# Staggering the last couple of graphs in a graph-convolution phase: even graph first, its routing and scatters beside the odd graph's last layer

### What does this kernel compute?

```python
x = x + gcn(layernorm(x), adj)     # relu(adj@(x@W1)+b1), relu(adj@(h@W2)+b2), adj@(h@W3)+b3
x = x + moe(layernorm(x))          # logits = x@Wr.T + br; softmax; top 2 of 8 experts;
                                   # gelu(x@W1[e]+b1[e])@W2[e]+b2[e], weighted by the two probabilities
x = x + attention(layernorm(x), adj)
x = x + moe64(layernorm(x))
```

### What does the change do?

In the last couple alone, TensorE does the odd graph's second layer in two halves, and the even graph's last product by W3 and its output layer run between them; then come the odd graph's product by W3, the even graph's transposition for the router, the odd graph's output layer and the even graph's logits. ScalarE and VectorE follow that order: VectorE normalises the even graph between the second half of the odd graph's layer two and its last low parts. Behind the couple, the even graph's count is taken before the odd graph's logits. The last scatters go graph by graph (even k = 0, even k = 1, odd k = 0, odd k = 1) rather than choice by choice. GpSimd's program for the couples is not touched: the scales of the last couple still come after all scatters of the couple before. Nothing is computed that was not computed before.

```diff
--- before.py
+++ after.py
@@ -316,7 +316,7 @@
                     ins = pool.tensor_tensor(x[:, g * T + t, :], x[:, g * T + t, :], bias3[:], ALU.add)
                 ins.then_inc(biased, 1)
 
-            def scatter(q, h, k):
+            def scatter(q, h, k, alone=False):
 
                 g = 2 * q + h
                 if k == 0:
@@ -324,7 +324,7 @@
                 else:
                     pool.wait_ge(scattered[h], 16 * (2 * T * q + T))
                 own_wait(pool, mark_pool)
-                at = 5 * q + 2 * k + h
+                at = 5 * q + (2 * h + k if alone else 2 * k + h)
                 pool.wait_ge(token_step, 5 * q + 1)
                 own_wait(pool, mark_pool)
                 pool.tensor_scalar(xn2[:, h, :, D].bitcast(U32), token[:], float(k * TOK + h * N), None, ALU.add)\
@@ -366,9 +366,9 @@
             couples(pool, NQ, couple)
             scale2(NQ - 1, 0)
             scale2(NQ - 1, 1)
-            for k in range(2):
-                for h in range(2):
-                    scatter(NQ - 1, h, k)
+            for h in range(2):
+                for k in range(2):
+                    scatter(NQ - 1, h, k, True)
             for h in range(2):
                 pool.wait_ge(scattered[h], 16 * 2 * T * NQ)
 
@@ -422,12 +422,12 @@
                     if t % 2:
                         mm.then_inc(done, 1)
 
-            def layer_two(q, h):
+            def layer_two(q, h, halves=range(KD)):
 
                 g = 2 * q + h
                 sh, sl = tokens(sumh, h), tokens(suml, h)
                 pe.wait_ge(sup1_lo, TB * g + TB)
-                for f in range(KD):
+                for f in halves:
                     col = slice(f * P, (f + 1) * P)
                     for t in range(T):
                         mm = exact(pe, p_feat[h][:, f, :], (sh[:, t, col], sl[:, t, col]),
@@ -494,18 +494,26 @@
                 layer_two(q, 0)
                 if not first:
                     route_counts(q - 1, 1)
-                layer_two(q, 1)
-                support(q, 0, 2, two_hi, two_lo, sup2_done)
-                support(q, 1, 2, two_hi, two_lo, sup2_done)
-                layer_out(q, 0)
-                layer_out(q, 1)
+                if last:
+                    layer_two(q, 1, [0])
+                    support(q, 0, 2, two_hi, two_lo, sup2_done)
+                    layer_out(q, 0)
+                    layer_two(q, 1, [1])
+                    support(q, 1, 2, two_hi, two_lo, sup2_done)
+                    route_turn(q, 0, False)
+                    layer_out(q, 1)
+                    route_logits(q, 0, False)
+                else:
+                    layer_two(q, 1)
+                    support(q, 0, 2, two_hi, two_lo, sup2_done)
+                    support(q, 1, 2, two_hi, two_lo, sup2_done)
+                    layer_out(q, 0)
+                    layer_out(q, 1)
 
             couples(pe, NQ, couple)
-            route_turn(NQ - 1, 0, False)
-            route_logits(NQ - 1, 0, False)
             route_turn(NQ - 1, 1, False)
+            route_counts(NQ - 1, 0)
             route_logits(NQ - 1, 1, False)
-            route_counts(NQ - 1, 0)
             route_counts(NQ - 1, 1)
 
         @block.scalar
@@ -532,9 +540,9 @@
                     act.wait_ge(mix_done, KD * g + f + 1)
                     act.activation(feats(sumh, h)[:, f, :], p_feat[h][:, f, :], ACT.Copy).then_inc(mix_hi, 1)
 
-            def evac_layer(q, h, layer, done, hi, ready):
-                g = 2 * q + h
-                for f in range(KD):
+            def evac_layer(q, h, layer, done, hi, ready, halves=range(KD)):
+                g = 2 * q + h
+                for f in halves:
                     act.wait_ge(done, KD * g + f + 1)
                     act.activation(feats(feath, h)[:, f, :], p_feat[h][:, f, :], ACT.Relu,
                                    bias=bias[:, layer, f:f + 1]).then_inc(hi, 1)
@@ -575,9 +583,13 @@
                 if not first:
                     exps(q - 1, 1)
                 evac_layer(q, 0, 1, two_done, two_hi, two_feat)
-                evac_layer(q, 1, 1, two_done, two_hi, two_feat)
-                evac_support(q, 0, sup2_done, sup2_hi)
-                if not last:
+                if last:
+                    evac_layer(q, 1, 1, two_done, two_hi, two_feat, [0])
+                    evac_support(q, 0, sup2_done, sup2_hi)
+                    evac_layer(q, 1, 1, two_done, two_hi, two_feat, [1])
+                else:
+                    evac_layer(q, 1, 1, two_done, two_hi, two_feat)
+                    evac_support(q, 0, sup2_done, sup2_hi)
                     split_x(q + 1, 0, False)
                 evac_support(q, 1, sup2_done, sup2_hi)
                 if not last:
@@ -592,8 +604,8 @@
             act.activation(wh[:], w[:], ACT.Copy).then_inc(w_split, 1)
             couples(act, NQ, couple)
             evac_router(NQ - 1, 0)
+            evac_router(NQ - 1, 1)
             exps(NQ - 1, 0)
-            evac_router(NQ - 1, 1)
             exps(NQ - 1, 1)
 
         @block.vector
@@ -628,9 +640,9 @@
                     low_part(dve, feats(suml, h)[:, f, :], p_feat[h][:, f, :], feats(sumh, h)[:, f, :])\
                         .then_inc(mix_lo, 1)
 
-            def split_layer(q, h, ready, lo):
-                g = 2 * q + h
-                for f in range(KD):
+            def split_layer(q, h, ready, lo, halves=range(KD)):
+                g = 2 * q + h
+                for f in halves:
                     dve.wait_ge(ready, KD * g + f + 1)
                     low_part(dve, feats(featl, h)[:, f, :], feat[:, h, f, :], feats(feath, h)[:, f, :]).then_inc(lo, 1)
 
@@ -748,18 +760,22 @@
                     route_rows(q - 1, 1)
                 if not last:
                     norm1_stats(q + 1, 1)
-                split_layer(q, 1, two_feat, two_lo)
-                if not last:
+                if last:
+                    split_layer(q, 1, two_feat, two_lo, [0])
+                    split_support(q, 0, sup2_hi, sup2_lo)
+                    residual_stats(q, 0)
+                    split_layer(q, 1, two_feat, two_lo, [1])
+                    norm2_apply(q, 0)
+                    split_support(q, 1, sup2_hi, sup2_lo)
+                else:
+                    split_layer(q, 1, two_feat, two_lo)
                     norm1_apply(q + 1, 0)
-                split_support(q, 0, sup2_hi, sup2_lo)
-                if not last:
+                    split_support(q, 0, sup2_hi, sup2_lo)
                     split_x(q + 1, 0)
                     norm1_apply(q + 1, 1)
-                split_support(q, 1, sup2_hi, sup2_lo)
-                if not last:
+                    split_support(q, 1, sup2_hi, sup2_lo)
                     split_x(q + 1, 1)
-                residual_stats(q, 0)
-                if not last:
+                    residual_stats(q, 0)
                     split_adj(q + 1, 0)
 
             dve.memset(member[:], 0.0).then_inc(init_dve, 1)
@@ -781,10 +797,11 @@
             dve.wait_ge(init_dve, 4)
             couples(dve, NQ, couple)
             residual_stats(NQ - 1, 1)
-            norm2_apply(NQ - 1, 0)
+            route_scores(NQ - 1, 0)
             norm2_apply(NQ - 1, 1)
             for h in range(2):
-                route_scores(NQ - 1, h)
+                if h:
+                    route_scores(NQ - 1, h)
                 route_choose(NQ - 1, h)
                 route_rows(NQ - 1, h)
```

### What did one profiled run look like?

One profiled execution on the slowest core, in us unless ns is written; L12 is line 12 of the kernel. 1 busy time (PEld: TensorE's weight loads), 2 busy tenths in 40 slices (PEclk: granted clock), 3 DMA queues, 4 the chain that ended last, 5 costly groups with the idle time before them and its releaser, 6 DMA issues. The chain is left out here.

```text
span 2362.9 us, 40142 instructions
## 1 busy us (share of the span) xinstructions
PE 2063.3 (87%) x12272; PEld 1519.9 (64%) x12272; DVE 1585.1 (67%) x3420; ACT 1215.7 (51%) x1745; POOL 1057.1 (45%) x1216
## 2 busy tenths in 40 slices
PE   7999999918999999959999999999999869999940
PEld 6998888817888888843444444444444448888840
DVE  6777777515666666636777777777777647767747
ACT  4444444305666666635555555555555427777730
POOL 2455555432333333333245544445552237777750
PEclk9999999958999999977999999999999879999975
DMA  7444444135555555523122122111121035655539
GB/s 272 149 165 164 172 175 155 37 125 164 170 177 182 181 176 176 155 94 107 54 77 70 59 97 71 54 56 55 57 73 39 3 98 180 190 168 188 185 135 362
DMA packets 136236, 311.14 MB, mean 132 GB/s; under 512 B 37164, under 2 KB 67985, under 8 KB 132080
## 3 DMA queue, kind: packets, MB, share of 16 engines
q1 hardware_dynamic: 104112, 268.01, 33.7%
q0 software_dynamic: 32064, 42.40, 5.3%
HBM read 203.93 MB, written 152.12 MB: 151 GB/s over the span
## 5 line engine op out<-in xcount | busy, mean ns | idle before, releaser
L1555 ACT ACTIVATE c_att<-c_att 128x1024 f32<-128x1024 f32 x256 | 270.8, 1058 | 284.3 <-DVE c_att L1757 281.9
L1757 DVE TENSOR_TENSOR c_att<-c_p_s,adj 128x1024 f32<-128x1024 f32 x256 | 300.2, 1213 | 93.3 <-PE c_p_o L1304 85.2
L867 POOL DMA_INDIRECT moe_y<-b_y,b_goal x156 | 166.1, 1065 | 357.0 <-DVE b_y L949 319.2
L2004 POOL DMA_INDIRECT moe_y<-d_y,d_goal x256 | 255.1, 997 | 116.7 <-ACT d_y L1975 54.6
L1291 PEld LDWEIGHTS c_p_s<-c_xcth,c_xpth 32*128 32x128 f32 x512 | 48.7, 188 | 242.7 <-DVE c_att L1757 122.0
L119 PE MATMUL b_p_y<-b_w2h,b_hh 128*128 128x256 f32 x624 | 182.0, 292 | 6.6 <-DVE b_hl L125 4.4
L1291 PE MATMUL c_p_s<-c_xcth,c_xpth 32*128 32x512 f32 x512 | 131.4, 511 | 59.8 <-DVE c_att L1757 58.9
L125 DVE TENSOR_TENSOR b_hl<-b_ht,b_hh 128x512 fp32r<-128x512 f32 x156 | 108.1, 693 | 100.8 <-ACT b_ht L1063 100.8
L120 PE MATMUL b_p_y<-b_w2l,b_hh 128*128 128x256 f32 x624 | 174.4, 280 | 0.0
L121 PE MATMUL b_p_y<-b_w2h,b_hl 128*128 128x256 f32 x624 | 174.3, 279 | 0.0
L335 POOL DMA_INDIRECT moe_in<-a_xn,a_rows x128 | 141.6, 1106 | 57.5 <-issue 29.2
(11 more groups left out here) (240 smaller groups left out, 6028.0 us busy)
## 6 DMA issues: line engine op xcount, KB each, us to landing
b_w<-in_moe_w SPq DMA_DIRECT2D x78, 512.0 KB, 4.5
moe_in<-a_zeros SPq DMA_DIRECT2D x65, 520.0 KB, 10.9
d_xin<-moe_in SPq DMA_DIRECT2D x64, 520.0 KB, 3.6
adj<-in_adj SPq DMA_DIRECT2D x32, 1024.0 KB, 7.1
b_xin<-moe_in SPq DMA_DIRECT2D x39, 520.0 KB, 6.0
c_g<-moe_y SPq DMA_DIRECT2D x32, 512.0 KB, 4.6
moe_y<-c_zeros SPq DMA_DIRECT2D x32, 512.0 KB, 6.7
d_w<-in_moe_w SPq DMA_DIRECT2D x64, 256.0 KB
```

Of the source, the lines that this page charges most:

```text
L867: pool.indirect_dma_start(out=m["moe0_y"], out_offset=bass.IndirectOffsetOnAxis(ap=goal[:, h, t:t + 1], axis=0), in_=y[:, h, t, :], in_off ...
L1555: act.activation(part, part, ACT.Tanh).then_inc(att_ready, 1)
L1757: dve.tensor_tensor(att[:, u % 2, 2 * c:2 * c + 2, :], p_s[:, 2 * c:2 * c + 2, :], adj[:, h, u % T, :].unsqueeze(1).broadcast_to([P, 2, N] ...
L2004: pool.indirect_dma_start(out=m["moe1_y"], out_offset=bass.IndirectOffsetOnAxis(ap=goal[:, h, t:t + 1], axis=0), in_=y[:, h, t, :], in_off ...
```

### How long did it take before?

| | |
|---|---|
| median of 3 runs | 2365.72 us (2363.44 to 2370.89) |
| the profiled execution | 2364.67 us, span 2362.9 us |
| last matmul of the last couple's layers ends | 463.0 us |
| routing of the last couple | 463 to 486 us |
| scatters of the couple before / of the last one, on GpSimd | 437.5 to 462.2 us / 481.8 to 507.4 us |
| first instruction of the next phase | 510.8 us |
| granted TensorE clock, 451 to 467 us / 467 to 511 us | 1.00 / 0.50 |
| the same in the next phase, where TensorE resumed at 541 us: 540 to 544 / 546 to 548 us | 0.50 / 1.00 |

### What did the forecast say?

The stage was taken to end on GpSimd, whose last 16 scatters await the even row numbers: 2.7 us later numbers plus 3.2 to 5.2 us of landings give +5.9 to +7.9, likeliest 7.3: 2373.0 us, range 2367 to 2378 us.

### Did it help?

The kernel needs nearly the same time, 0.44% more.

| | kernel before | changed kernel |
|---|---|---|
| median, 11 runs each | 2365.86 us (2362.55 to 2372.26) | 2376.52 us (2372.2 to 2383.61) |
| ratio | | 1.0044, 95% interval 1.0032 to 1.0056 |
| span of the profiled execution | 2362.9 us | 2378.8 us |
| a. even count of the couple before, on TensorE | 434.23 us | 435.51 us |
| b. even graph's scale ready, on GpSimd | 463.82 us | 465.08 us |

The account below looks back on a forecast made before the run.

Parts of the forecast that it names:

- the prediction's chain: Last couple: TensorE waits 4.14 us for GpSimd's even scale (463.8 us), resumes at half clock, odd output layer ends about 474.4 us.
- the term that the prediction mis-sized: VectorE, odd normalisation (5.8 us) then exponentials to row numbers (4.0 us) in turn: even numbers at about 484.3 us, 2.7 us later.
- its row numbers: Even graph's row numbers, which GpSimd's last 16 scatters await: forecast at about 484.3 us, 2.7 us later.
- its landings: Last scatters in the new order: two added waits for landing, 1.6 to 2.6 us each exposed, 3.2 to 5.2 us.
- The half clock: TensorE after its wait: eight transposes at 1.97 us, to 467.4 us, and the odd output layer half slow.
- The ways to end not slower: Strongest case against a slowdown: full clock and no gap in the first scatters, about 2368 us; within 0.3% had chance 0.45.
- a clock that stays full: TensorE keeps its full clock despite the wait before the odd output layer: 2 us less than the likeliest time.
- a 2 us gap inside the first group of scatters: GpSimd's idle time inside the first of the last scatters, seen at 484 us, would go.

### Why was the prediction right on the direction and too small by a third?

The change was to get the even graph's rows out beside the odd graph's last layer. The prediction was that it would lose instead, 7.3 us, because the even graph's normalisation waits for GpSimd; measured were 10.7 us (2376.52 against 2365.86 us, ratio 1.0044, interval 1.0032 to 1.0056), inside the range of 2367 to 2378 us. The direction was not held firmly: slower by over 0.3% had a chance of 0.47, within 0.3% one of 0.45.

In what follows the stage is the time from the even graph's row count of the couple before, on TensorE, to the first GpSimd instruction of the next phase. Each length is from one trace.

**The main cause, shown.** Three engines run programs in order whose orders did not fit the new one. Together they cost 12.5 us of the stage, while the staggering itself shortens it by 3.6 us: with all three put right the stage took 73.0 us, against 85.5 us changed and 76.6 us before. Put right one at a time they gave 5.4, 3.9 and 3.4 us:

- GpSimd computes the even graph's scale only behind the 16 scatters of the couple before, at the same point as before the change. TensorE, which now has the even graph's transposition ahead of the odd output layer, waits 4.44 us for it and comes back at half clock. With the scale taken ahead of the last four of those scatters the stage was 5.4 us shorter. This was the prediction's chain. Put on one time base (the traces are 1.28 us apart at the start of the stage), the scale was forecast for 463.8 us and came at 463.8, the end of the odd output layer was forecast for 474.4 us and came at 473.6.
- The scatters graph by graph expose the landing of the first four of each graph, because the next four overwrite the token number in the same rows: 1.81 and 1.83 us, forecast 1.6 to 2.6 us each. With the old order of the scatters the stage was 3.9 us shorter; the whole time, 8.6 us over before with an interval from 4.7 to 13.3 us, does not resolve this.
- ScalarE evacuates the odd graph's transposed rows before it takes the even graph's exponentials. **This is the term that the prediction mis-sized.** It took VectorE to do the odd normalisation and the even choice directly in turn and put the even row numbers 2.7 us later. In the trace VectorE idles 3.23 us between the two, and the scatters start 5.2 us later (0.8 us are won back, since the odd output layer ended that much before its forecast). With the two ScalarE calls in their old order the stage was 3.4 us shorter. The swap of these calls stands in the diff; the prediction did not follow it against the order of the other engines.

**The sum, mended.** 5.2 us for the row numbers, 3.5 us for the two landings and 0.2 us at the barrier make the 8.9 us that the stage measured. The forecast of 7.3 us came that near partly by luck: its row numbers were 2.5 us too early, but its landings, 4.6 us in the likeliest sum, were 1.1 us too long. The other 1.8 us of the 10.7 are not located. The interval of the whole reaches down to 7.6 us, so they may be nothing. The phases behind took no longer in four kernels with the same code there (1848.7 to 1851.6 us against 1852.1 us before), but 1857.8 us in the one trace of the changed kernel, an execution 4 us above its median; that stays open.

**The clock.** The half clock was forecast and came, but as a small part: transposes of 1.97 us against 1.04, and an output layer of 6.75 us (468.17 to 474.92) against 6.02 us (462.71 to 468.73) where the early scale kept the clock full, at most 1.7 us together.

**The ways to end not slower.** They were a clock that stays full and the disappearance of a 2 us gap inside the first group of scatters, together put at about 2368 us (2 and 2 us off the likeliest 2373.0 leave 2369). Neither came: the clock fell, and the gap was 2.10 us in both kernels.

**Why the staggering gains so little even when mended.** With all three put right the odd output layer ends 5.2 us later than before, counted from the start of the stage, and the even row numbers come 8.8 us sooner behind it (the scatters start 10.0 us after its end rather than 18.7); that leaves 3.6 us. More is not gained, by the trace of that kernel, because TensorE took the even logits behind the whole odd output layer (at 468.52 us with all three edits), and VectorE chooses the even experts behind the odd graph's residual and normalisation (474.37 us). So the even graph's rows, normalised at about 460 us, are scattered from 479.7 us on. No run moved these two. The 16 scatters, some 26 us of GpSimd's time, are as long as before. The early scale alone, without the staggering, was not run; before the change VectorE normalised the even graph 1.95 us after its scale was ready and did not wait for it, so nothing points to a gain from that alone.

From issue to landing these scatters took 2.6 us (median), before and after. A sentence of the Trainium skill bears on this: its page "DMA: Bandwidth & Descriptors", section "Anatomy of one DMA — SWDGE (gpsimd) path", gives a DMA a fixed cost of about 2.0 us, mostly the confirmation that the last byte has landed. The trace's 2.6 us are near that; what they consist of no run here shows.

### What carries over to other kernels?

When one graph, tile or batch is to run ahead of another, follow it through the in-order program of every engine: one instruction in the wrong place holds back everything behind it. Here a 0.2 us exponential, moved behind a copy that came late, cost 3.4 us, and a 1.3 us scale left in its old place 5.4 us. Look first at the engine that gives the result last (here GpSimd, busy with the couple before), for no reordering of the others can pass it. Alternating the two graphs' rows hid the landing of scatters whose source is overwritten; taking one graph after the other exposed it, 1.8 us each time.

### What did the runs show of the hardware?

After idle times of 4.1 to 4.5 us the granted TensorE clock was at half in all the kernels, and eight transposes then took 1.97 us rather than 1.04. Where the gap before the odd output layer was closed, the clock stayed full throughout that layer. In the changed kernel, work resumed at 466.55 us had the full clock back just before 470 us, some 3.3 us on; with the scatter order alone put back it took 2.9 us (465.63 to about 468.5 us), and in the next phase of the kernel before some 4.6 us (541.0 to about 545.6 us).

In most cases an indirect scatter of 128 rows took GpSimd 0.97 us and the next started 0.30 us behind it; 16 of them with their four token numbers took 25.6 us where no landing was exposed. Between the first and the second of the last 16 the gap was 2.10 us in all six kernels; its cause is open. A landing exposed by the overwriting of the source cost 1.8 to 2.0 us in the three kernels that had one.
